# SyncE's later input transfers wait for the query and key weights

## What was changed

SyncE waits for both query and key transfers after its first four issues, and issues everything else behind that wait.

```diff
             sp.dma_start(con[:], consts).then_inc(S["consts_loaded"], 16)
+            for k in range(KD):
+                sp.wait_ge(S[f"wqk{k}_loaded"], 16)
             sp.dma_start(gw[:, :, G_W1R:G_END], gatw[:, :, G_W1R:G_END]).then_inc(S["fold_w_loaded"], 16)
             sp.dma_start(cw[:], ctxw).then_inc(S["ctx_loaded"], 16)
             sp.dma_start(wqkv_sb[:, :, QK:3 * D], wqkv[:, :, QK:3 * D]).then_inc(S["wv_loaded"], 16)
```

## The computation

```python
x = _layernorm(x + attn(x, w_qkv, b_qkv, w_out, b_out))
#   q, k, v = split(x @ w_qkv.T + b_qkv);  q, k = rope(q), rope(k)
#   softmax(q k^T * scale + causal) v,  then  @ w_out.T + b_out
x = _layernorm(x + gat(gat(ctx, x, W0, a0, b0), x, W1, a1, b1))
#   e = leaky_relu(self_n + neigh_m) + MASK_VAL * (1 - adj);  elu(softmax(e) feat + b)
x = _layernorm(x + moe(x) + sigmoid(x @ shared_gate) * shared_ffn(x))
```

## Where the time went without the edit

| what | us |
|---|---|
| median of the runs | 126.15 |
| the profiled execution, its own time | 126.35 |
| its span, first to last instruction (core 7) | 124.6 |
| TensorE busy (share of the span) | 113.3 (91%) |
| VectorE, ScalarE, GpSimd busy | 77.3, 62.2, 21.0 |
| ScalarE's queue: issue of the two query and key transfers | 0.79, for 0.88 in all |
| SyncE's queue: issue of the value columns of `wqkv` | 3.87, landed 6.8 later |
| SyncE's queue: issue of the fourth and last feed-forward transfer | 12.10, for 0.69 |
| time to landing of the two transfers of the up weights | 18.2 and 26.1 |
| share of the 16 DMA engines busy, 6 to 9, 9 to 12, 12 to 15 us | 0.89, 0.58, 0.87 |
| the same, 36.5 to 37.0, 37.0 to 37.5, 37.5 to 38.0 us | 0.34, 0.27, 0.00 |

### One profiled run, no edit

One profiled execution on the slowest core, in us unless ns is written; L12 is line 12 of the kernel. 1 busy time (PEld: TensorE's weight loads), 2 busy tenths in 40 slices (PEclk: granted clock), 3 DMA queues, 4 the chain that ended last, 5 costly groups with the idle time before them and its releaser, 6 DMA issues.

```text
span 124.6 us, 2096 instructions; the slowest of 8 cores (123.5 to 124.6 us)
## 1 busy us (share of the span) xinstructions
PE 113.3 (91%) x777; PEld 78.8 (63%) x777; DVE 77.3 (62%) x217; ACT 62.2 (50%) x148; POOL 21.0 (17%) x35
## 2 busy tenths in 40 slices
PE   7999998999997997789998979999999999999940
PEld 2344887765664562357656445446799999999820
DVE  2206867978211788999895645747999768523231
ACT  4230564885879272898423984107266576113000
POOL 7000791000475003950000000012000000000010
PEclk9999999999999999999999999999999999999997
DMA  3995999999970798900000000000000000000001
GB/s 91 212 223 108 291 309 343 330 358 334 328 294 0 193 359 294 316 24 0 0 5 0 0 0 0 0 3 5 0 0 0 0 0 5 0 0 0 0 0 42
DMA packets 3067, 13.92 MB, mean 112 GB/s; under 512 B 305, under 2 KB 1713, under 8 KB 2418
## 3 DMA queue, kind: packets, MB, share of 16 engines
q1 hardware_dynamic: 2770, 13.27, 34.1%
q10 hardware_dynamic: 288, 0.52, 1.7%
HBM read 13.66 MB, written 0.13 MB: 111 GB/s over the span
## 4 chain that ended last, share of the span: by engine, by line
PE 41%; issue 30%; DVE 14%; ACT 11%; POOL 1%; POOLq 0%; DVEq 0%
PE PS L502 11%; ACT work L376 5%; DVE work L987 3%; PE PS L511 3%; PE PS L643 3%; PE PS L561 3%; PE PS L721 3%; ACT work L367 2%; ACT qk L382 2%; PE PS L620 2%; PE PS L567 2%; PE PS L598 2%; PE PS L628 1%; PE PS L537 1%; PE PS L574 1%
## 5 line engine op out<-in xcount | busy, mean ns | idle before, releaser
L502 PE MATMUL PS<-const-bfloat16-1.0 128*128 128x512 bf16 x103 | 30.6, 414 | 1.5 <-PEq L1235 0.8
L502 PEld LDWEIGHTS PS<-const-bfloat16-1.0 128*128 128x128 bf16 x103 | 10.4, 105 | 12.8 <-issue 5.5
L829 PE MATMUL PS<-w,spare 128*128 128x352 f32 x96 | 18.0, 336 | 0.0
L829 PEld LDWEIGHTS PS<-w,spare 128*128 128x128 f32 x96 | 15.7, 188 | 0.4
L376 ACT ACTIVATE work<-work,gmin 128x256 f32<-128x256 f32 x24 | 12.1, 512 | 4.6 <-DVE gmin L987 4.5
L308 POOL TENSOR_TENSOR rstd<-vareps,mhalf 128x1 f32<-128x1 f32 x4 | 2.3, 585 | 69.8 <-DVE vareps L966 69.8
L845 PE MATMUL PS<-probs,work 128*128 128x256 f32 (+1 forms) x56 | 13.3, 381 | 0.0
L367 ACT ACTIVATE work<-PS,self 128x256 f32<-128x256 f32 x24 | 9.4, 487 | 4.4 <-PE PS L574 4.4
L1131 DVE SCALAR_TENSOR_TENSOR qk<-gy,comb,PS 128x176 f32<-128x176 f32 x20 | 6.9, 393 | 6.7 <-PE PS L829 6.7
L845 PEld LDWEIGHTS PS<-probs,work 128*128 128x128 f32 (+1 forms) x56 | 10.2, 190 | 1.4 <-issue 0.3
L721 PE MATMUL PS<-con,work 128*128 128x128 f32 x48 | 7.7, 283 | 2.5 <-ACT work L376 2.1
(11 more groups left out here) (167 smaller groups left out, 196.6 us busy)
## 6 DMA issues: line engine op xcount, KB each, us to landing
probs<-in_wdown SPq DMA_DIRECT2D x1, 3584.0 KB, 14.6
wg_sb<-in_wgate SPq DMA_DIRECT2D x2, 1760.0 KB, 17.8
wu_sb<-in_wup SPq DMA_DIRECT2D x2, 1760.0 KB, 22.1
wqkv_sb<-in_wqkv ACTq DMA_DIRECT2D x2, 256.0 KB, 3.8
gw<-in_gatw SPq DMA_DIRECT2D x1, 371.0 KB, 6.9
xT_sb<-in_xT SPq DMA_DIRECT2D x2, 128.0 KB, 3.5
wqkv_sb<-in_wqkv SPq DMA_DIRECT2D x1, 256.0 KB, 6.8
x<-in_bvo SPq DMA_DIRECT2D x1, 256.0 KB, 9.4
```

The costliest lines, as they stand in the source:

```text
L502: pe.matmul(PS[:, bank, 0:cols], warm[:, 0:P], warm[:, 0:cols], start=True, stop=True, skip_group_check=True)
L829: mm = pe.matmul(PS[:, bank + c % 2, 0:CH], a, b, start=(n == 0), stop=(n == len(terms) - 1))
```

## On the chip

Slower: a run takes 2.4% more time than it did.

The kernel became slower. The ratio of the time after to the time before is 1.0242, with a 95% interval of 1.0195 to 1.0288, which is about 3.05 us on the 126.15 of before. The profiled execution takes 129.15 us against 126.35, and its span is 127.4 us (core 3) against 124.6 (core 7). Executions in which one die ran at a lower granted clock than the other, or which took over 1.5% more than the fastest of their kernel, enter no comparison.

The account below looks back on a forecast made before the run. The prediction took TensorE, not the transfers, to bound the start, with later transfers landing inside their slack. It summed 126.15 + 0 to 0.3 us, so no change, and predicted 126.3 us, between 125.6 and 127.4.

Parts of the forecast that it names:

- The start is bound by TensorE's warm-up, and nothing is gained there: At the start: 14 warm-up matmuls run 6.08 us from 0.83, query and key weights arrive by about 5.3, so nothing gained.
- SyncE goes on at about 5.0: At SyncE's wait: the graph weights, issued at 2.56 before, go at about 5.0, some 2.4 us later.
- The graph weights land at 10 to 11, inside their slack: Ahead of the fold: landing 5 to 6 us after issue, needed at 11.83, with 2.4 us of slack.
- The value weights land at 13.1 at most, wanted at 13.82: Ahead of TensorE's use of the value weights: their landing moves from 10.7 to 13.1 at most, still in time.
- The tail lands at 39.5 to 40.6, and ScalarE may start as late as 40.5: Last feed-forward transfer, landing at about 38.2 before: its delay still lets ScalarE's rounding start in time, costing 0 to 0.1 us.
- The slack of 1.7 us: At ScalarE's first rounding: it starts at 38.83 but may start as late as 40.5, since VectorE takes it up at 41.28.
- The light stretch of 9 to 12 us: In the transfer train: slack share from 9 to 12 us takes up part of the 2.4 us push on the tail.
- The stated way to slower: Drained queue restarts slowly, fold waits 1 us, feed-forward weights land near 42, VectorE 1.7 us late: 128.8 us; slower chance 0.05.

## Afterwards

### Why the prediction was wrong

The forecast was no change, 126.3 us, as every transfer put off by the wait would still land inside its slack. Measured were 3.05 us more (ratio 1.0242). The main cause is that the wait leaves the DMA engines nearly idle ahead of a train of transfers that has no room behind it: on core 3, the slowest, their share from 6 to 9 us is 0.30 instead of 1.02, the last gate and up weights (the tail) land 2.9 us later (43.56 instead of 40.66), ScalarE's rounding and VectorE's step ahead of the attention's division wait for them, and the span grows by the same 2.9 us. Close behind stands a second loss from the same wait, the late value weights on TensorE: core 5, where they and not the tail set the time, spans 126.4 us against the 127.4 of core 3. With both taken away, while SyncE still waits for the query and key weights but has issued the graph, context and value weights first, and the rounding waits for the first half of its weights alone, the kernel takes 0.9992 of the time before.

- **The start is bound by TensorE's warm-up, and nothing is gained there.** Right in its outcome: the query and key weights landed no sooner on the whole with the transfers behind them held (the later of the two 3.8 to 5.9 us after its issue before the change, 3.9 to 5.9 after, and sooner on core 0 alone). The warm-up is not the bound on every core: on core 3 the first projection waited for these weights, 0.31 us before the change and 0.44 after.
- **SyncE goes on at about 5.0.** This step failed first. It took the landing on core 7, the slowest core and the only one on the page, for all eight. The forecast's own estimate had these weights there by about 5.3. Core 7 did go on at 5.5; the others at 5.2 to 7.2, and core 3 issued its graph weights at 7.16, 4.6 us later than before and not 2.4. On core 3 the second of the two transfers had landed at 7.1 before the change too (5.9 us after an issue at 1.2).
- **The graph weights land at 10 to 11, inside their slack.** Nearly right: 10.7 on core 3 (7.16 + 3.5), but core 5 waited 0.55 us for them.
- **The value weights land at 13.1 at most, wanted at 13.82.** Failed for the same reason: on core 3 they land at 14.6 (8.47 + 6.1), 1.5 us past that bound, and TensorE waits 0.90. On core 5 it waits 1.02, its granted clock falls to 0.50 from about 14 to 17 us, and the value projection takes 3.61 us, not 1.99. That a stall could cost clock was not in the sum at all. The Trainium skill, "TensorE: Matmul & The Clock Gate", Part 1, says that a clock gate passes half or all of the array's clock by how busy TensorE has been recently. The trace of core 5 agrees, with 1.00 before the two waits and 0.50 after them; a core that waited 1.44 us once, in the kernel with the tail's wait taken away, kept 1.00.
- **The tail lands at 39.5 to 40.6, and ScalarE may start as late as 40.5.** The step that cost most. The slack of 1.7 us was read on core 7, where the tail was not waited for; on cores 3 and 5 ScalarE already waited 1.89 and 2.60 us for it before the change and started at 40.66 and 40.14. On core 3 the later landing goes straight into the time. On core 7 the step came out: its tail lands at 40.5, and its span is 124.4 us against 124.6. The light stretch of 9 to 12 us, which was to take up part of the push, did so on core 7 (its share rose from 0.58 to 0.80), but on core 3 the share fell from 0.88 to 0.61. After the change the tail lands at 40.2 to 43.6, and ScalarE waits for it on every core, 0.99 to 3.57 us. From 18 to 36 us the train of core 3 runs at 329 to 345 GB/s before and 336 to 346 after, so it wins nothing of the hole back. The Trainium skill, "HBM Reference", Specifications, gives about 358 GB/s as a core's share when both cores of a pair stream; the trace stays somewhat below it.
- **The stated way to slower**, the fold waiting 1 us and the feed-forward weights landing near 42 for 128.8 us, had the right links, and its chance of 0.05 was too small. Its size came near the measured 129.2 us partly by luck: it added the fold's wait to the late chunk, where the two losses overlap, and the weights that TensorE waited for on most cores were the value weights, 0.27 to 1.02 us.

How large each loss is: with the tail's wait alone taken away the kernel took 1.0132 of before (1.0058 to 1.0207), so the early stall by itself is worth some 1.7 us. With only the gate and up weights held back until 13.7 to 15.2 us, and no early weight late, it took 1.016 (1.0065 to 1.0255), 2.0 us. The two do not add up core by core, since the division waits for the later of TensorE's attention sums and the rounded weights: in the profiled execution of the changed kernel the tail came last on six cores, the slowest among them, and TensorE's path on cores 5 and 6. What is not settled is which of the two ended last in the executions without a profile. In two of them the slowest core's mean granted clock is 0.976 or 0.977, lower than on any core of the kernel before (0.987 and more), which points to the early stall there. Nor is it settled to better than a per cent what the tail's wait costs inside the changed kernel: without it the time fell from 1.0242 to 1.0132 of before, and the two intervals just overlap.

### What to carry to other kernels

In these runs a wait among issues was paid in idle time of the transfer engines, not in the delay of the issue it stood before: gate and up weights issued 3 us later cost nothing while earlier transfers still filled the queue, and a wait on an emptying queue cost what it left idle, at the far end of the train. Before putting transfers off, look for the last one that anything waits for, on every core and not only on the slowest: a core that is not the slowest can have no slack left, as core 3 here. If such a wait is wanted, put it behind enough issues to cover it.

### What was not expected of the hardware

The same two query and key transfers, issued at the same time on all cores, let SyncE go on anywhere from 5.2 to 7.2 us, and holding back what followed them did not bring them in sooner. A stall of TensorE of 0.55 and another of 1.02 us were followed by 3 us at half clock on one core, while one of 1.44 us on another left the clock at 1.00. Length alone does not settle it: in an execution of the changed kernel with its gate and up transfers split (131.38 us), a single stall of 1.39 us was followed by 0.50 as well. On core 3 of the kernel before, the DMA engines' share is 0.13 or less from 38 us on, and the last up weights count as landed only at 40.63; on core 7 they had landed by 38.2.
